# Scores of a linear-attention layer as three fp16 products instead of one fp32 product

### Which function is being tuned?

```python
q, k, v = x @ Wq.T, x @ Wk.T, x @ Wv.T          # x: layer-normed, (8, 2048, 512)
phi_q, phi_k = elu(heads(q)) + 1, elu(heads(k)) + 1   # 16 heads of 32, chunks of 128 tokens
kv = einsum('bhncd,bhnce->bhnde', phi_k, v)     # S_prev, Z_prev: sums over the earlier chunks
A = einsum('bhncd,bhnsd->bhncs', phi_q, phi_k)  # the scores
A = where(tril(128 x 128), A, 0)
num = A @ v + phi_q @ S_prev
den = A.sum(-1) + phi_q . Z_prev + 1e-6
attn = (num / den) @ Wp.T + bp
xh = x @ Hadamard(512); xq = quantise_4_bit(xh per token); wq = ternary(w)
out = x_in + attn + xq @ wq.T
```

### What does the change do?

Each chunk's phi_q is split into q_hi (ACT) and q_lo (POOL), two buffers each. The scores become k_hi.q_hi + k_hi.q_lo + k_lo.q_hi, accumulated in PSUM: 48 fp16 matmuls a chunk of 32 rows by 128 columns, in place of 16 fp32 ones (which the trace counts as 32). The first chunk's q_lo is made on POOL between keys_by_token(0) and the last butterflies, the second's after the variance work. The low parts of the next x for tiles 2 and 3 go from POOL to DVE.

```diff
@@ POOL
+                def query_low(j):
+                    pool.wait_ge(qhi_ready, TILES * i + j + 1)
+                    wait(pool, a_full, TILES * i + j - 1)
+                    pool.tensor_tensor(q_lo[:, j % 2, :, :], phi_q[:, :, cols(j)], q_hi[:, j % 2, :, :],
+                                      ALU.subtract).then_inc(qlo_ready, 1)
                 pool.wait_ge(qz_ready, KC * (i + 1))
                 keys_by_token(0)
+                query_low(0)
                 for t in range(TILES):
                     last_butterfly(i, t)
                 if not last:
                     layer_norm_rstd(i + 1)
+                query_low(1)
                 keys_by_token(1)
                 keys_by_token(2)
+                query_low(2)
                 y_low(0)
                 scale_ffn(0)
                 keys_by_token(3)
                 y_low(1)
-                if not last:
-                    next_low(2)
+                query_low(3)
                 scale_ffn(1)
                 add_residual(i, 0)
                 y_low(2)
-                if not last:
-                    next_low(3)
@@ ACT
+                def query_high(j):
+                    if j == 0:
+                        act.wait_ge(q_ready, KC * (i + 1))
+                    wait(act, a_full, TILES * i + j - 1)
+                    act.activation(q_hi[:, j % 2, :, :], phi_q[:, :, cols(j)], ACT.Copy).then_inc(qhi_ready, 1)
                 hadamard_odd(0)
                 values(0)
+                query_high(0)
                 hadamard_odd(1)
...
                 hadamard_odd(3)
+                query_high(1)
                 move_residual()
                 round_off(0)
                 values(2)
+                query_high(2)
                 next_x(0)
...
                 values(3)
+                query_high(3)
@@ DVE
                 add_state(2)
+                next_low(2)
                 divide(2)
...
                 add_state(3)
+                next_low(3)
                 divide(3)
@@ PE, scores(j)
-                        pe.wait_ge(q_ready, KC * (i + 1))
+                        for m in range(KC):
+                            pe.wait_ge(klo_ready[m], TILES * (i + 1))
                     else:
                         pe.wait_ge(a_ready, 2 * (TILES * i + j))
+                    pe.wait_ge(qlo_ready, TILES * i + j + 1)
                     for m in range(KC):
-                        for h in range(HPB):
-                            rows = slice(h * HEAD_DIM, (h + 1) * HEAD_DIM)
-                            mm = pe.matmul(ps_r[:, h, m * CHUNK:(m + 1) * CHUNK], phi_k[rows, m, cols(j)],
-                                           phi_q[rows, m, cols(j)], start=True, stop=True, skip_group_check=True)
+                        for at, (k_part, q_part) in enumerate(((k_hi, q_hi), (k_hi, q_lo), (k_lo, q_hi))):
+                            for h in range(HPB):
+                                rows = slice(h * HEAD_DIM, (h + 1) * HEAD_DIM)
+                                mm = pe.matmul(ps_r[:, h, m * CHUNK:(m + 1) * CHUNK], k_part[rows, m, cols(j)],
+                                               q_part[rows, j % 2, m, :], start=(at == 0), stop=(at == 2),
+                                               skip_group_check=True)
                     mm.then_inc(a_full, 1)
```

More of the change, by code:

```diff
@@ L120, in layer_kernel @@
         kt_hi, kt_lo = sb("kt_hi", [P, TILES, E], F16), sb("kt_lo", [P, TILES, E], F16)
+        q_hi, q_lo = sb("q_hi", [P, 2, KC, CHUNK], F16), sb("q_lo", [P, 2, KC, CHUNK], F16)
         a_sb = sb("a_sb", [P, KC, HPB * CHUNK], F32)
@@ L214, in layer_kernel @@
         k_turned = sem("k_turned")
+        qhi_ready, qlo_ready = sem("qhi_ready"), sem("qlo_ready")
         ktok_ready = sem("ktok_ready")
@@ L444, in y_low @@
                                        ALU.subtract).then_inc(ylo_ready, 1)
-                def next_low(t):
-                    pool.wait_ge(xn_ready, TILES * (i + 1) + t + 1)
-                    pool.tensor_tensor(xl[:, t, :], xn[:, t, :], xh[:, t, :], ALU.subtract).then_inc(xlo_ready[t], 1)
+                def query_low(j):
[3 more added lines that the diff above has]
+                                      ALU.subtract).then_inc(qlo_ready, 1)
                 key_low(0)
```

### What does the profiler show before the change?

How to read it: one execution, slowest core, us unless ns; L and a number is a source line. 1 busy time by engine, 2 the same in 40 slices (tenths; PEclk the granted TensorE clock), 3 DMA queues, 4 the chain that set the end, 5 groups by cost and what they waited for, 6 DMA issues and landing times.

```text
span 2016.7 us, 61248 instructions
## 1 busy us (share of the span) xinstructions
PE 1975.4 (98%) x24146; PEld 1061.3 (53%) x24146; DVE 1629.5 (81%) x2445; ACT 1194.9 (59%) x2007; POOL 1343.3 (67%) x1186
## 2 busy tenths in 40 slices
PE   4999999999999999999999999999999999999998
PEld 3555555555555555555555555555555555555554
DVE  7888778877778878788878788887788787788785
ACT  4655656656556656556556556565566565566563
POOL 4666766666766666766667666667666667666674
PEclk7999999999999999999999999999999999999999
DMA  4443334443334434344334344433343333443332
GB/s 153 88 99 89 93 75 115 100 102 91 83 85 112 98 94 101 65 105 107 97 89 103 64 115 103 99 91 84 84 115 97 99 96 76 92 110 97 91 84 60
DMA packets 399754, 191.63 MB, mean 95 GB/s; under 512 B 355952, under 2 KB 356080, under 8 KB 399728
## 3 DMA queue, kind: packets, MB, share of 16 engines
q1 hardware_dynamic: 399728, 191.27, 40.0%
HBM read 72.68 MB, written 34.60 MB: 53 GB/s over the span
## 4 chain that ended last, share of the span: by engine, by line
PE 93%; DVE 3%; POOL 1%; issue 1%; DMA 1%; ACT 1%; POOLq 0%; SPq 0%; DVEq 0%; ACTq 0%
PE ps_r L889 32%; PE ps_o L889 18%; PE ps_r L952 8%; PE ps_o L952 8%; PE ps_r L1002 7%; PE ps_y L1042 6%; PE ps_o L908 6%; PE ps_y L1012 4%; PE ps_t L1030 2%; PE ps_y L943 2%; DVE z_cum L743 1%; PE ps_y L889 1%; DVE phi_k L734 0%; POOL y_lo L443 0%; DMA z_cum<-den_rows 0%
## 5 line engine op out<-in xcount | busy, mean ns | idle before, releaser
L542 ACT ACTIVATE phi_e<-ps_r,g_neg 128x512 f32<-128x512 f32 x256 | 175.9, 687 | 309.9 <-PE ps_r L889 307.8
L800 DVE TENSOR_TENSOR a_sb<-ps_r,causal 128x1024 f32<-128x1024 f32 x256 | 300.8, 1216 | 25.9 <-PE ps_r L1002 25.9
L432 POOL TENSOR_TENSOR k_tok<-kt_hi,kt_lo 128x512 f32<-128x512 f16 x128 | 147.4, 1162 | 223.0 <-DVE z_cum L754 223.0
L438 POOL TENSOR_TENSOR ffn<-ffn,ws_row 128x512 f32<-128x512 f32 x128 | 169.3, 1323 | 174.5 <-ACT ffn L521 174.5
L743 DVE TENSOR_TENSOR_SCAN z_cum<-phi_k,z_carry 128x512 f32<-128x512 f32 x128 | 271.4, 2120 | 8.1 <-DVE phi_k L734 0.5
L393 POOL TENSOR_TENSOR o_sb<-both,xb 128x512 f32<-128x512 f32 x128 | 204.7, 1599 | 70.0 <-DVE both L656 70.0
L521 ACT ACTIVATE ffn<-ps_o,u_max 128x512 f32<-128x512 f32 x128 | 87.7, 685 | 233.9 <-PE ps_o L908 233.9
L426 POOL TENSOR_TENSOR k_lo<-phi_k,k_hi 128x512 f16<-128x512 f32 x128 | 204.3, 1616 | 27.4 <-ACT k_hi L530 27.4
L443 POOL TENSOR_TENSOR y_lo<-y_sb,y_hi 128x512 f16<-128x512 f32 x128 | 148.4, 1159 | 109.7 <-ACT y_hi L585 109.7
L384 POOL TENSOR_TENSOR u_round<-u_pair 128x256 f32<-128x256 f32 x256 | 178.4, 729 | 34.0 <-DVE u_pair L764 34.0
L544 ACT ACTIVATE phi_z<-ps_r,phi_scale,g_qk 128x512 f32<-128x512 f32 x256 | 197.5, 771 | 0.0
(11 more groups left out here) (187 smaller groups left out, 4554.8 us busy)
## 6 DMA issues: line engine op xcount, KB each, us to landing
x_in<-in_L_attn_x_dram SPq DMA_DIRECT2D x32, 1024.0 KB, 5.5
z_cum<-den_rows SPq DMA_DIRECT2D x128, 256.0 KB, 4.5
out_dram<-o_sb SPq DMA_DIRECT2D x32, 1024.0 KB, 4.5
xt_hi<-xh SPq DMA_TRANSPOSE x128, 2.4
xt_lo<-xl SPq DMA_TRANSPOSE x128, 2.4
kt_hi<-k_hi SPq DMA_TRANSPOSE x128, 3.8
kt_lo<-k_lo SPq DMA_TRANSPOSE x128, 3.0
qt<-q SPq DMA_TRANSPOSE x128, 2.4
```

Of the source, the lines that this page charges most:

```text
L432: pool.tensor_tensor(k_tok[:, j, :], kt_hi[:, j, :], kt_lo[:, j, :], ALU.add).then_inc(ktok_ready, 1)
L438: pool.tensor_tensor(ffn[:, j % 2, :], ffn[:, j % 2, :], ws_row[:], ALU.mult).then_inc(ffn_ready, 1)
L542: act.activation(phi_e[:, m % 2, :], ps_p[m % 2], ACT.Relu, scale=g_neg[:, w:w + 1]).then_inc(parts, 1)
L800: dve.tensor_tensor(a_sb[:, 2 * b:2 * b + 2, :].rearrange("p m (h n) -> p h m n", h=HPB), ps_r[:, :, 2 * b * CHUNK:2 * (b + 1) * CHUNK].re ...
```

### How fast was the old version?

| | before |
|---|---|
| median time | 2018.86 us |
| profiled execution: time / span | 2018.41 / 2016.7 us |
| PE busy | 1975.4 us (98%), granted clock 0.993 |
| DVE busy | 1629.5 us (81%) |
| POOL busy | 1343.3 us (67%) |
| ACT busy | 1194.9 us (59%) |
| chain that ended last: PE, of it the scores | 93%, 7% |

### Did it help?

The kernel needs nearly the same time, 0.3% more.

The changed kernel takes 2024.03 us (2023.59 to 2025.74, 6 runs) against 2017.88 us (6 runs) before: ratio 1.003, 95% interval 1.0019 to 1.0041. It is about 6 us slower; the spans of the two profiled executions differ by 5.6 us (2022.3 against 2016.7).

What follows compares the result with a forecast made beforehand. TensorE was taken to bound the kernel. A 1.2 us delay against 3 x 0.4 us saved summed to about zero a group, 0 to +10 us in 32 groups: 2020 us, 8 times in 10 between 1994 and 2040 us.

Steps and rivals of the forecast that it cites:

- Work leaves TensorE, and TensorE bounds the kernel: Whole kernel: TensorE, busy 98% of the span, bounds it; fewer cycles pay only if operands come as early as before.
- The size of the fp16 scores: Scores on TensorE: 0.72 us a chunk in place of 1.11, so 0.4 us saved a chunk, 1.6 us a group.
- The delay through GpSimd and VectorE: Early q_lo passes on GpSimd: v of chunk 2 starts 0.65 us late, the scores of chunk 1 1.2 us late.
- The casts and the moved passes fall into idle time: ScalarE's casts and VectorE's two more low parts, 0.65 us each, fall into idle time.
- The rival, a faster kernel at 2003 us: Delayed chain takes up part, scores reach 0.66 us, a group gains about 0.5 us; chance 0.40 for over 0.2% faster.

### Why was the prediction right on the outcome, and where its sum was off?

**The main cause.** The scores of each of a group's four chunks (0 to 3) are 0.33 us shorter, 42 us in 32 groups, but by the start of chunk 1's scores TensorE has lost 1.53 us a group, 49 us: it is 1.20 us later there than before, with 0.33 us less to do. One low-part pass of 1.16 us, put on GpSimd ahead of the first u_round pass, delays VectorE's maximum and with it the emptying of the PSUM bank that v of chunk 2 needs; a second such pass, for chunk 1, is not ready when chunk 1's scores could start. TensorE waits 0.8 and 0.6 us there in every group (25.5 and 17.5 us in the trace). With both passes left out and all else of the change kept, the kernel took 1997.2 us and not 2024.0. With the fp32 scores put back and the side work kept, it took 2054.4 us.

**What the forecast committed to.** It said 2020 us, next to the 2018.9 us of before, with a chance of 0.40 for faster and 0.40 for slower. So it left the sign open; what it claimed, and what came true, is that gain and loss nearly cancel.

**Work leaves TensorE, and TensorE bounds the kernel.** Right in kind: TensorE's busy time fell by 36 us. The fp16 scores by themselves, with no side work, brought the kernel to 1994.2 us. But operands that come as early as before were not enough to be paid in full: 24 of the 42 us came through.

**The size of the fp16 scores.** The prediction took 0.72 us a chunk and 0.4 us saved; the chunk measured 0.78 us and saved 0.33. The groups of four matmuls do follow each other about 0.055 us apart, so 12 of them are 0.66 us; the rest, 0.12 us, lies nearly all at the join behind them, where the next product starts 0.16 us after the last group (1075.62 and 1075.78). This term was mis-sized: 3 chunks x 0.07 us x 32 groups is 6.7 us, which turns its sum of zero a group into the slowdown that was measured (6.2 us).

**The delay through GpSimd and VectorE.** The prediction had v of chunk 2 start 0.65 us late and the scores of chunk 1 start 1.2 us late. Taken from the start of chunk 0's scores, v of chunk 2 came after 1.68 us (1061.55 to 1063.23) against 1.11 before, so 0.57 us late; the scores of chunk 1 came after 7.00 us against 5.80, 1.20 us late. Both waits were foreseen, by engine and pass. That the 1.20 us fits to the hundredth is in part luck, for two errors cancel: the chain took up more of the 1.16 us than foreseen, so that the bank came free and GpSimd reached the second pass 0.70 us late and not 0.85, and TensorE began 0.15 us after that pass ended (1068.40 and 1068.55), which the sum had at nothing. From there on the scores of chunks 1, 2 and 3 bring their savings in full: +1.20 - 3 x 0.33 = +0.21 us a group, 6.7 us in all, where 6.2 us was measured.

**The casts and the moved passes fall into idle time.** This held but for a small rest: without the two early low-part passes, the kernel with four ScalarE casts and two more VectorE passes a group took 1997.2 us against 1994.2 us with no side work, and its TensorE places agree within 0.01 us up to the first ternary product. The 0.09 us a group that part them stand ahead of chunk 3's scores, which there start only when GpSimd has that chunk's low part.

**The rival, a faster kernel at 2003 us.** It asked that the delayed chain take up part of the delay and that the scores come to 0.66 us. The chain did take up 0.15 us more than the sum had, but the scores of chunk 1 were late by the full 1.20 us, and the scores took 0.78 us.

**What the prediction didn't see**, and what the two traces alone don't show: the saving of the first two chunks is nearly all lost even with no side work. Between a group's first Hadamard tile and its first ternary product, a chain over GpSimd, VectorE and ScalarE is nearly as long as TensorE's own work. With the fp16 scores alone, TensorE saved 0.66 us in chunks 0 and 1 and reached the ternary product only 0.09 us sooner (18.72 against 18.81 us). It waited 0.18 us for VectorE to empty the bank for v of chunk 2, and lost another 0.37 us to ScalarE, which was late to empty the bank that held v of chunk 3. When ScalarE did that one pass earlier, the kernel fell from 1994.2 to 1982.1 us. That wait also explains most of why leaving out the low part of chunk 1 alone brought 5 us and not the 20 expected, and why the fp16 scores alone brought 24 us and not 38. It doesn't explain why leaving out the low part of chunk 0 alone brought 23 us and not 32: in that kernel TensorE doesn't wait for ScalarE there, and the scores of chunk 1 came 0.81 us earlier where 1.0 was expected.

### What carries over to other kernels?

An engine that is 98% busy can still have, in one stretch, a chain on other engines that is only 0.1 to 0.2 us shorter than its own work (TensorE could start v of chunk 2 only 0.13 us sooner than before, and the ternary product 0.09 us); before freeing its cycles, ask in each stretch what stands ready how much earlier than it is used. In-order engines pass a delay on to work that doesn't need it: a pass of 1.16 us on GpSimd delayed TensorE through a maximum on VectorE, though neither the maximum nor the bank had to do with the scores. Where new operands must be made, put the pass behind what feeds the bottleneck, or make it in an earlier idle stretch, and count only the chunks behind the last such wait as a gain.

### What did the runs show of the hardware?

Forty-eight fp16 matmuls of 32 rows by 128 columns, four heads in four row bands, take 0.78 us; groups of four start 0.055 us apart. The full fp16 products of the Hadamard tiles, 128 rows by 128 columns, also start 0.055 us apart in this trace, so in the stream four small matmuls cost no more than one of the same columns that fills the array. The Trainium skill, "TensorE: Matmul & The Clock Gate", section "Part 3: Packing small matmuls — row/col tiling", says that matmuls in distinct row groups run at the same time; this trace agrees, with four every 0.055 us.

The fp32 scores, 16 matmuls that the trace counts as 32, took 1.11 us. Three fp16 products in their place thus cost 0.70 of the fp32 time (0.78 / 1.11), not the larger saving that the column count of the fp16 products alone (0.66 us, 0.59) suggests.
